# Attention with two of eight query tiles per head transposed by DMA in f16 parts, and the weighted values gathered into two steps

## What was changed

The tiles of a head are taken in the order 0, 2, 4, 6, 1, 3, 5, 7. For two of the eight (tiles 0 and 1, steps 0 and 4) the f32 transposes on TensorE and the copies out of PSUM are gone. ScalarE's exponential gets a bias raised by 14 ln 2, GpSimd cuts the result into a high and a low f16 part, and the SP queue turns each part of 128 x 1024 by one transposing DMA into `probs_cut_T`; v is cut in the same way. The first chunk of 256 queries is multiplied in three f16 passes (high by high, high by low, low by high), the other three in f32 as before. The weighted values of four key tiles go together into steps 3 and 7, the two that have no transposes. The copies of the halves that are left are seven by ScalarE (nine before) and five by VectorE (seven before). Besides, the loads of the first two heads are issued earlier, q comes in one load for both its copies, the head's result goes out in one store in another layout, and v is scaled by 16 at its projection.

```diff
+PROBS_LOG_SCALE = 14 * math.log(2)
...
-                        act.activation(v_out[:, j], bank, ACT.Copy, scale=1 / WEIGHT_SCALE).then_inc(product_hi, 1)
+                        act.activation(v_out[:, j], bank, ACT.Copy, scale=OUT_SCALE / WEIGHT_SCALE).then_inc(product_hi, 1)
...
+            def load_first_heads():
+                sp.wait_ge(rel_stored, s.B * DMA)
+                for stored in (q_stored, k_stored, v_stored):
+                    sp.wait_ge(stored, (NCH - 1) * TT * DMA)
+                for p in range(2):
+                    load_scores_operands(sp, s, scratch, keep, p, p)
+                    load_skew(sp, s, scratch, keep, p, p)
+                    load_values(sp, s, scratch, keep, p, p)
...
+                if not more:
+                    load_first_heads()
                 for j in range(TT):
...
+    sp.dma_start(keep["q_parts"][:, p], bass.AP(scratch["q"], n * 2 * HEAD, [[s.S, 2 * s.DK], [0, 2], [1, s.S]])
+                 ).then_inc(keep["q_loaded"][p], DMA)
+    for part in (HI, LO):
+        sp.dma_start(keep["k_parts"][part::2, p], bass.AP(scratch["k"], n * 2 * HEAD + part * s.S,
+                                                          [[2 * s.S, s.DK], [0, 2], [1, s.S]])
                      ).then_inc(keep["k_loaded"][p], DMA)
...
-    for part in (HI, LO):
-        pool.dma_start(bass.AP(scratch["o"], part * s.T * s.D + m * s.DK * s.S, [[QC, 4], [s.S, s.DK], [1, QC]]),
-                       o_cut[:, p, part]).then_inc(keep["o_stored"][p], DMA)
+    pool.dma_start(bass.AP(scratch["o"], m * s.DK * 2 * s.S, [[2 * QC, 4], [2 * s.S, s.DK], [1, 2 * QC]]),
+                   o_cut[:, p]).then_inc(keep["o_stored"][p], DMA)
...
+    ORDER = [0, 2, 4, 6, 1, 3, 5, 7]
+    BY_DMA = {0: 0, 4: 1}
+    LATER_TILES = QT - len(BY_DMA)
+
+    def slot_of(step):
+        return 4 if step == 4 else step % 4
+
     items, first_item = [], []
     for t in range(QT):
         first_item.append(len(items))
+        if (t - LAG) % QT in BY_DMA:
+            items.append(("hole", t, 0))
+            continue
         items += [("half", t, 0), ("half", t, 1)]
-        if t == 3:
-            items.append(("hole", t, 0))
         if t == 5:
             items.append(("spread", t, 0))
     PER = len(items)
     T_BANKS = 3
     assert PER % T_BANKS == 0
-    ACT_HALVES = {(t, 0) for t in range(QT)} | {(3, 1)}
+    ACT_HALVES = {(t, 0) for t in range(QT)} | {(6, 1)}
...
-    VALUES_NEXT = {4: (0, 1), 6: (2, 3)}
-    VALUES_AFTER = {0: (4, 5), 2: (6, 7)}
+    VALUES_NEXT = {7: (0, 1, 2, 3)}
+    VALUES_AFTER = {3: (4, 5, 6, 7)}
...
+        neg_max_scaled = sb("neg_max_scaled", [P, 2, len(BY_DMA)], F32)
+        probs = sb("probs", [P, 5, S], F32)
+        probs_cut = keep["qk_cut"]
+        probs_cut_T = sb("probs_cut_T", [P, 2, 2, QT, len(BY_DMA) * P], F16)
+        v_cut = sb("v_cut", [P, 2, 2, QT, DK], F16)
...
-        probs_T = sb("probs_T", [P, 2, QT, S], F32)
+        probs_T = sb("probs_T", [P, 2, QT, LATER_TILES * P], F32)
...
+        def columns(step):
+            return slice((ORDER[step] - len(BY_DMA)) * P, (ORDER[step] - len(BY_DMA) + 1) * P)
...
+            def turn_probs(n, p, u):
+
+                for part, ready in ((HI, probs_high), (LO, probs_low)):
+                    sp.wait_ge(ready, n * 2 + u + 1)
+                    if not isinstance(n, int):
+                        settle(sp, sp_gate)
+                    if part == HI and real(n, 2):
+                        sp.wait_ge(values_ready, n - 1)
+                        if not isinstance(n, int):
+                            settle(sp, sp_gate)
+                    sp.dma_start_transpose(out=probs_cut_T[:, p, part, :, u * P:(u + 1) * P],
+                                           in_=probs_cut[:, 2 * u + part].rearrange("p a b -> p (a b)")
+                                           ).then_inc(probs_turned[u], DMA)
+
+            def head(i, p):
+                n = i * 2 + p
+                if real(n, 1) and not (isinstance(n, int) and n == NH - 1):
+                    scores_side(n + 1, 1 - p)
+                turn_probs(n, p, 0)
+                if real(n, 2):
+                    values_side(n, p)
+                turn_probs(n, p, 1)
...
+            def cut_probs(n, u):
+
+                step = 4 * u
+                pool.wait_ge(probs_ready, QT * n + step + 1)
+                if real(n, 1):
+                    pool.wait_ge(probs_turned[u], n * 2 * DMA)
+                settle(pool, pool_gate)
+                high, low = (probs_cut[:, 2 * u + part].rearrange("p a b -> p (a b)") for part in (HI, LO))
+                pool.tensor_copy(high, probs[:, slot_of(step)]).then_inc(probs_high, 1)
+                pool.wait_ge(probs_high, n * 2 + u + 1)
+                pool.tensor_tensor(low, probs[:, slot_of(step)], high, ALU.subtract).then_inc(probs_low, 1)
+
+            def cut_values(i, n, p):
+
+                pool.wait_ge(v_loaded[p], (i + 1) * DMA)
+                if real(n, 2):
+                    pool.wait_ge(values_ready, n - 1)
+                settle(pool, pool_gate)
+                pool.tensor_copy(v_cut[:, p, HI], v_head[:, p]).then_inc(v_high, 1)
+                pool.wait_ge(v_high, n + 1)
+                pool.tensor_tensor(v_cut[:, p, LO], v_head[:, p], v_cut[:, p, HI], ALU.subtract).then_inc(v_low, 1)
...
+                    if t in (2, 6) and real(n):
+                        cut_probs(n, t // 4)
                     if t == 5 and real(n, 2) and real(n):
 
                         cut_and_store_head(pool, s, scratch, keep, n - 2, p)
+                    if t == QT - 1 and real(n):
+                        cut_values(i, n, p)
...
+                    if t in BY_DMA and real(n):
+                        dve.wait_ge(bias_done, QT * n + t + 1)
+                        if real(n, 2):
+                            dve.wait_ge(probs_ready, QT * n + t - 2 * QT + 1)
+                        dve.tensor_scalar(neg_max_scaled[:, p, BY_DMA[t]:BY_DMA[t] + 1], neg_max[:, col:col + 1],
+                                          PROBS_LOG_SCALE, None, ALU.add).then_inc(scaled_max, 1)
...
+                        tile = ORDER[unit]
+                        m = n if t > 0 else n - 1
+                        if unit in BY_DMA:
+                            bias = neg_max_scaled[:, par, BY_DMA[unit]:BY_DMA[unit] + 1]
+                            act.wait_ge(scaled_max, m * 2 + BY_DMA[unit] + 1)
+                            if real(n, 1):
+                                act.wait_ge(probs_low, (m - 1) * 2 + BY_DMA[unit] + 1)
+                        else:
+                            bias = neg_max[:, par * QT + tile:par * QT + tile + 1]
+                            act.wait_ge(bias_done, QT * n + t)
+                            if real(n, 1) or t >= 5:
+
+                                last = first_item[(t - 2) % QT] + 1 - (PER if t < 2 else 0)
+                                act.wait_ge(item_ready, count(n, last))
                         if t == 1 and real(n, 2):
                             act.wait_ge(recip_done, n - 1)
-                        act.activation(probs[:, unit % 4], biased[:, unit % 4], ACT.Exp, bias=neg_max[:, col:col + 1],
-                                       scale=-1.0, accum_out=row_sum[:, par, unit:unit + 1]).then_inc(probs_ready, 1)
+                        act.activation(probs[:, slot_of(unit)], biased[:, unit % 4], ACT.Exp, bias=bias,
...
+                    pe.wait_ge(v_low, n)
+                    for turned in probs_turned:
+                        pe.wait_ge(turned, n * 2 * DMA)
                     if real(n, 2):
                         pe.wait_ge(o_ready, n)
-                for c in range(CHUNKS):
+                for c, (a, b) in enumerate(PASSES, 1):
+                    pe.matmul(values[0:DK], v_cut[:, par, a, kt], probs_cut_T[:, par, b, kt],
+                              start=(kt == 0 and c == 1), stop=(kt == QT - 1 and c == len(PASSES)))
                     ins = pe.matmul(values[c * DK:(c + 1) * DK], v_head[:, par, kt],
-                                    probs_T[:, par, kt, c * QC:(c + 1) * QC],
+                                    probs_T[:, par, kt, (c - 1) * QC:c * QC],
...
-                            ins = pe.matmul(bank, q_parts[:, p, t * P:(t + 1) * P],
+                            ins = pe.matmul(bank, q_parts[:, p, ORDER[t] * P:(ORDER[t] + 1) * P],
...
-        "o": nc.dram_tensor("o_scratch", [2, s.NH * s.DK, s.S], F16),
+        "o": nc.dram_tensor("o_scratch", [s.NH * s.DK, 4, 2, s.S // 4], F16),
...
```

More of the change, by code:

```diff
@@ L21 @@
+import math
 from contextlib import ExitStack
@@ L559, in _ @@
                 chunk(c, True)
[L561 to L567, removed]
             chunk(NCH - 1, False)
@@ L633, in load_attention @@
     half = s.S // s.CH
[L634 to L637, removed]
+    eng.dma_start(keep["o_in"][:], bass.AP(
+        scratch["o"], (e // half) * (s.D * 2 * s.S) + (e % half) * 2 * s.CH,
```

(72 more changed lines are left out.)

## The program it belongs to

```python
q, k, v = layernorm(x) @ w_q.T, ctx @ w_k.T, ctx @ w_v.T   # each to (4, 16, 1024, 32)
scores = einsum('bhqd,bhkd->bhqk', q, k) / sqrt(32) + rel_emb[i - j + 1023]   # one bias per head and distance
attn = softmax(where(mask, scores, -1e9))
x = x + (attn @ v).reshape(4, 1024, 512) @ w_o.T
t = layernorm(x).reshape(8, 512, 512)                       # one expert per 512 tokens
x = x + gelu(t @ w1 + b1) @ w2 + b2                         # w1: 8 x 512 x 2048
```

## The kernel as it stood

| | before |
|---|---|
| time, median of 3 runs | 2097.12 us (2096.39 to 2098.04) |
| profiled execution, its own time | 2098.35 us |
| its span in the trace | 2096.4 us |
| PE busy | 2033.1 us, 97% |
| DVE busy | 1472.2 us, 70% |
| ACT busy | 1260.9 us, 60% |
| POOL busy | 242.8 us, 12% |
| DMA | 274.47 MB, mean 131 GB/s |

### One profiled run, no edit

How to read it: one execution, slowest core, us unless ns; L and a number is a source line. 1 busy time by engine, 2 the same in 40 slices (tenths; PEclk the granted TensorE clock), 3 DMA queues, 4 the chain that set the end, 5 groups by cost and what they waited for, 6 DMA issues and landing times. The chain is left out here.

```text
span 2096.4 us, 44065 instructions
## 1 busy us (share of the span) xinstructions
PE 2033.1 (97%) x14194; PEld 1146.0 (55%) x14194; DVE 1472.2 (70%) x2467; ACT 1260.9 (60%) x2135; POOL 242.8 (12%) x413
## 2 busy tenths in 40 slices
PE   7999979999999999999999999799999999999999
PEld 5444436666666666666666666444444444444444
DVE  5755528888888888888888888576465555645452
ACT  4333329999999999999999999433233232323221
POOL 1100001121111112112111111200000000000000
PEclk9999989999999999999999999999999999999999
DMA  6877674433333333343333333355343534535210
GB/s 215 216 219 196 185 201 149 127 105 103 118 116 104 109 123 107 102 127 107 104 112 121 105 105 98 117 186 186 121 144 105 150 120 141 177 112 164 81 41 21
DMA packets 261324, 274.47 MB, mean 131 GB/s; under 512 B 147664, under 2 KB 197968, under 8 KB 261200
## 3 DMA queue, kind: packets, MB, share of 16 engines
q1 hardware_dynamic: 241232, 228.32, 35.9%
q0 software_dynamic: 20032, 45.30, 6.9%
HBM read 216.20 MB, written 42.47 MB: 123 GB/s over the span
## 5 line engine op out<-in xcount | busy, mean ns | idle before, releaser
L887 DVE CUSTOM_DVE_ANT_0 biased<-ps_attend,skew 128x1024 f32<-128x1024 f32 x512 | 619.0, 1218 | 123.2 <-PE ps_attend L980 110.0
L924 ACT ACTIVATE probs<-biased,neg_max 128x1024 f32<-128x1024 f32 x512 | 590.5, 1153 | 70.6 <-DVE neg_max L887 53.2
L997 PE MATMUL ps_attend<-ident,probs 128*128 128x128 f32 x4096 | 553.3, 275 | 22.6 <-ACT probs_T L937 12.8
L997 PEld LDWEIGHTS ps_attend<-ident,probs 128*128 128x128 f32 x4096 | 472.6, 141 | 161.8 <-ACT probs_T L937 46.4
L1207 ACT ACTIVATE hidden<-ps_feed,b1T 128x512 f32<-128x512 f32 x128 | 88.0, 687 | 495.4 <-PE ps_feed L1376 495.3
L1376 PE MATMUL ps_feed<-xT,w_cut 128*128 128x512 f16 x1536 | 351.9, 381 | 1.8 <-DVE xT L1267 1.4
L1386 PE MATMUL ps_feed<-w_cut,h_cut 128*128 128x512 f16 x1536 | 349.8, 379 | 0.0
L937 ACT COPY probs_T<-ps_attend 128x512 f32<-128x512 f32 x576 | 324.6, 574 | 15.3 <-PE ps_attend L997 15.3
L980 PE MATMUL ps_attend<-k_parts,q_parts 128*128 128x512 f16 x1024 | 308.7, 383 | 4.4 <-issue 3.7
L903 DVE COPY probs_T<-ps_attend 128x512 f32<-128x512 f32 x448 | 304.0, 679 | 1.4 <-PE ps_attend L997 1.2
L960 PE MATMUL ps_attend<-probs_T,v_head 128*32 128x256 f32 x4096 | 273.7, 385 | 0.6 <-DVE o_head L876 0.6
(11 more groups left out here) (86 smaller groups left out, 1465.4 us busy)
## 6 DMA issues: line engine op xcount, KB each, us to landing
weights_in<-in_w SPq DMA_DIRECT2D x128, 512.0 KB, 4.8
skew<-rel_scratch SPq DMA_DIRECT2D x64, 960.0 KB, 4.8
q_parts<-q_scratch SPq DMA_DIRECT2D x128, 128.0 KB, 2.7
k_parts<-k_scratch SPq DMA_DIRECT2D x128, 128.0 KB, 2.8
c_in<-in_ctx SPq DMA_DIRECT2D x8, 1024.0 KB, 5.8
x_in<-in_x POOLq DMA_DIRECT2D x8, 1024.0 KB, 7.1
k_scratch<-qk_cut SPq DMA_DIRECT2D x32, 256.0 KB, 2.5
v_scratch<-v_out SPq DMA_DIRECT2D x32, 256.0 KB, 2.5
```

Source lines behind the costliest of these rows:

```text
L887: dve.tensor_tensor_reduce(out=biased[:, t % 4], in0=ps[:, 2 * (t % 2):2 * (t % 2) + 2].rearrange("p b k -> p (b k)"), in1=skew[:, p, at:a ...
L924: act.activation(probs[:, unit % 4], biased[:, unit % 4], ACT.Exp, bias=neg_max[:, col:col + 1], scale=-1.0, accum_out=row_sum[:, par, uni ...
L997: ins = pe.transpose(bank[:, k * P:(k + 1) * P], probs[:, (t - LAG) % 4, kt * P:(kt + 1) * P], ident[:])
```

## Expected

The prediction took ScalarE to bound each attention head: 14.3 us plus 0.1 for waits, 14.4, against TensorE's 13.7. The gain of 1.5 us a head, 96 us in all, with perhaps 2 or 3 from earlier loads, gave 1998 us, range 1965 to 2065.

## Measured

New time over old: 0.9848, so faster.

The changed kernel takes 2066.24 us (median of 4, 2063.67 to 2066.36) against 2096.77 us (median of 4, one run more than the table of the kernel before has); the ratio is 0.9848, 95% interval 0.9836 to 0.9860. It is faster by 30.5 us, or 1.5%: a gain clear of the interval, a third of the 99 us that were forecast, and outside the range of 1965 to 2065 us by one microsecond. Where "faster" asks for 2%, it counts as the same, to which the forecast gave a chance of 0.03.

A forecast was written before the change was run, and what follows sets the result against it.

The forecast's parts named there:

- the 99 us that were forecast: Whole run: 1.5 us a head, 96 us in all in attention, plus perhaps 2 or 3 us from earlier loads.
- the forecast of 14.4: Attention, time of one head after the change: ScalarE ends last at about 14.3 us, plus 0.1 us for waits.
- ScalarE's head to 14.3 us: Attention: ScalarE's 15.4 us a head falls by two copies of 0.57 us, 1.15 us, to about 14.3 us.
- TensorE at 13.7 us: Attention: TensorE's 15.91 us a head loses 16 of 64 transposes, worth 2.2 us, leaving about 13.7 us.
- 0.1 us for waits: Attention: waits add only 0.1 us to ScalarE's 14.3 us a head.
- The sum: ScalarE before the change: eight times 1.81 us, a ninth copy of 0.57 and a reciprocal spread of 0.4, 15.4 us a head.
- I leave their time alone: TensorE in attention: weighted values keep their time, though the first of four column groups runs three f16 passes beside f32.
- The two engines off the path: Attention: GpSimd at about 12 to 13 us a head, the DMA queue about 12.5 with loads; both under 14.4.
- The strongest way to the other side: Attention: transposing DMAs take nearer 1.9 us per 512 columns, queue 17.7 us a head, about 2210 us; chance of slower 0.17.
- The earlier loads of the first heads: End of the projection: loads ahead of the last transposes and stores may give 2 or 3 us more.

## Afterwards

### Why the prediction was right in direction and wrong in size

**The main cause.** What decided the time was where the weighted values stand in TensorE's order, against the waits of the other engines. The change freed 2.1 us of TensorE and 1.5 us of ScalarE in a head (391.6 of 400 us of a head of 15.87 against 348.6 of 15.43, and 366.5 against 337.9), and the head got shorter by 0.44 us only (15.87 to 15.43). TensorE, VectorE and ScalarE go through 8 tiles in program order with two slots for scores. In half a head of the changed kernel (7.62 us) the links follow on one another: scores, bias step, exponential, ScalarE's copy, the transposes that need its bank, scores, and then four key tiles of weighted values, with 2.4 us between those scores and the next. TensorE is idle for 1.1 us ahead of those transposes, and then has the weighted values to do ahead of the next scores, for which VectorE stands idle 1.9 us a head and ScalarE behind it. With two of the four key tiles done one step earlier, during that idle time, and two behind, half a head takes 7.03 us in the trace, a head 14.55 us and the kernel 2008.7 us against 2066.2, by nothing but the order: 0.88 of the 1.03 us a head by which the forecast of 14.4 was missed. With four together in two other steps, on top of transposes, the kernel took 2107.8 us.

It was not the move into two steps as such: with the weighted values put back exactly where they were before the change, in pairs, the kernel took 2063.6 us. The steps that had served eight transposed tiles no longer served six. Why is only partly seen (a wait of 0.6 us a head for VectorE to take up the last head's result, and longer waits for scores), and whether an order better than 2008.7 us exists was not tried.

**A second link in the same loop.** The addition of 14 ln 2 to the row maximum stood behind a copy of 0.69 us on VectorE, and ScalarE's exponential waited for it. Moved ahead of the copy it gave 30 us (2036.1 us); with the weighted values also divided over four steps, it cost 11 us (2020.1 against 2008.7).

**The step that failed.** The prediction summed ScalarE's head to 14.3 us, put TensorE at 13.7 us, let the longer of the two set the head and added 0.1 us for waits. The waits were the fault: ScalarE stands idle 2.4 us a head (57.0 and 5.6 us over 26 heads). The kernel before already had 1.0 us a head of such waits (19.1 and 5.8 us over 25 heads), and VectorE waiting 0.96 and 0.73 us for scores that stand behind weighted values:

```profile
360.38 1.23 DVE L887 CUSTOM_DVE_ANT_0 biased<-ps_attend,skew 128x1024 f32<-128x1024 f32 x1 [0.96 <-PE ps_attend L980]
...
364.69 1.23 DVE L887 CUSTOM_DVE_ANT_0 biased<-ps_attend,skew 128x1024 f32<-128x1024 f32 x1 [0.73 <-PE ps_attend L980]
```

Of the sums, TensorE's held: 13.7 us against 13.4 us busy (348.6 of 400 us). ScalarE's did not: it is busy 13.0 us a head (337.9 of 400 us), not 14.3, and was busy 14.5 us before (366.5 of 400 us), not 15.4. The sum took eight times 1.81 us, one distance between two exponentials (others with one copy between them, in the same head, were 1.61 and 1.74 us), and had about 0.9 us in it that was not work; the saving was 1.5 us where 1.15 were put. These errors are opposite to that of the waits and hid 1.3 us of it: 13.0 + 2.4 us were measured, 14.3 + 0.1 us forecast.

"I leave their time alone" was right for the weighted values' own time (1.87 us for four key tiles, where two took 1.0), and missed that their place decides which waits they fill and which they lengthen. The diff showed both moves, the weighted values to steps 3 and 7 and the addition behind the copy.

The Trainium skill ("PSUM — Partial Sum Buffer", Engine vs sequencer instructions) says that the queues of ScalarE and VectorE are strictly first in, first out and that matmuls start in program order. The trace agrees for TensorE: the scores of 612.88 us start only behind the last weighted value, though the bias step that began at 609.77 us and took 1.21 us had by then read out their slot.

**The two engines off the path: right, with more room than thought.** GpSimd was put at 12 to 13 us a head and is busy 249.0 of 400 us, 9.6 us: 1024 columns took it 1.04 and 2.15 us, less than four times the 0.40 and 0.68 us of 256 columns. The queue of the DMA turns was put at 10 us a head for them; each issue of 128 x 1024 took 1.27 us, as long as one of 128 x 512, so four are 5 us. The head of 14.55 us with the same work on both shows that neither set the time of the changed kernel.

**The strongest way to the other side** was that the DMA turns would set each head, with 2210 us. It did not come: between 500 and 900 us, 26 heads, TensorE waited for them 0.4 us in all.

**The earlier loads of the first heads** were forecast to give 2 to 3 us. In the traces they take away a wait of 5.7 us for the last DMA turns of the projection; in the median of four executions, putting them back cost 0.7 us, less than the spread. What they are worth stays open.

### What to carry to other kernels

When engines pass tiles round in program order, with one or two slots between them, a sum of busy times is a floor and not a forecast (13.4 us of work on the busiest engine, a head of 15.43): follow one tile round the loop and add up its links. Work that nobody waits for soon (here the weighted values) belongs where its engine would be idle, and not right ahead of a hand-over that the others wait for; here the same instructions gave 2008.7 to 2107.8 us by their place alone. A tiny operation that another engine waits for is worth moving ahead of the long one beside it only as long as the loop waits there, which is a matter for a run: the same move gave 30 us in one order and cost 11 us in another.

### What the runs showed of the hardware

- A transposing DMA of 128 x 1024 f16 took 1.27 us to issue, the same as one of 128 x 512, and landed after 3.2 us (median); the plain load of `q_parts`, 256 KB as well, took 0.60 us to issue and landed after 3.1 us. The Trainium skill ("Advanced Engine Details and Errata", X-Bar Transpose (TRN2)) says that transposing DMAs are as fast as plain ones; the trace agrees on the time to landing at this size, with both beside other loads on the same queue; the issue took the queue twice as long.
- Three f16 passes in one column group ran beside f32 passes in the other three without a loss: two key tiles took 1.00 us so (605.71 to 606.71 us in the run with four steps of two) and 1.00 us in f32 alone (358.56 to 359.56 us before the change); four took 1.87 us.
- With GpSimd busy 62% of the time (249.0 of 400 us; 18% before), VectorE's bias step stayed at 1218 ns and its copy at 677 ns (1218 and 679 before).
